# Graph layer 1's weight product in three passes of split halves, with the low half of its input made on VectorE

**Profile.** How to read it: one execution, slowest core, us unless ns; L and a number is a source line. 1 busy time by engine, 2 the same in 40 slices (tenths; PEclk the granted TensorE clock), 3 DMA queues, 4 the chain that set the end, 5 groups by cost and what they waited for, 6 DMA issues and landing times. The chain is left out here.

```text
span 519.7 us, 10173 instructions
## 1 busy us (share of the span) xinstructions
PE 487.4 (94%) x3268; PEld 419.8 (81%) x3268; DVE 387.3 (75%) x914; ACT 372.3 (72%) x783; POOL 289.9 (56%) x390
## 2 busy tenths in 40 slices
PE   5999999889999899999999996979999999999994
PEld 3888888768777798898887785858998899888883
DVE  1478877858778757777676787377988899889883
ACT  1577877777557656666755654478899999999993
POOL 1246666652333323322321447455899999999865
PEclk9999999999999999999999998879999999999998
DMA  5611110000000000000000000000121112111102
GB/s 141 186 40 53 52 40 1 2 21 1 0 0 1 1 1 3 0 2 0 1 0 2 0 22 20 0 21 23 42 62 42 42 58 66 43 42 43 37 28 61
DMA packets 29972, 15.60 MB, mean 30 GB/s; under 512 B 960, under 2 KB 29920, under 8 KB 29920
## 3 DMA queue, kind: packets, MB, share of 16 engines
q1 hardware_dynamic: 29424, 14.62, 9.6%
q10 hardware_dynamic: 496, 0.34, 0.3%
HBM read 10.76 MB, written 4.19 MB: 29 GB/s over the span
## 5 line engine op out<-in xcount | busy, mean ns | idle before, releaser
L591 ACT ACTIVATE late<-bank,gate_bias 128x512 f32<-128x512 f32 (+1 forms) x252 | 144.7, 638 | 40.1 <-PE bank L963 36.2
L480 POOL TENSOR_TENSOR seq_lo<-late,seq_hi 128x512 fp32r<-128x512 f32 (+1 forms) x36 | 44.8, 1244 | 105.2 <-DVE seq_hi L757 98.1
L909 PE MATMUL bank<-seq_lo,wih_hi 128*128 128x512 f32 (+1 forms) x252 | 94.0, 373 | 4.0 <-POOL seq_lo L499 4.0
L904 PE MATMUL bank<-seq_hi,wih_hi 128*128 128x512 f32 (+1 forms) x252 | 95.9, 381 | 0.0
L905 PE MATMUL bank<-seq_hi,wih_lo 128*128 128x512 f32 (+1 forms) x252 | 93.9, 373 | 0.0
L597 ACT ACTIVATE late<-late 128x512 f32<-128x512 f32 (+1 forms) x72 | 41.9, 582 | 59.7 <-DVE late L743 33.6
L650 ACT ACTIVATE late<-late,neg_max 128x128 f32<-128x128 f32 x256 | 81.5, 394 | 3.9 <-DVE neg_max L860 2.6
L480 POOL TENSOR_TENSOR state_lo<-late,state_hi 128x512 fp32r<-128x512 f32 (+1 forms) x36 | 43.5, 1209 | 72.5 <-DVE state_hi L757 70.5
L752 DVE SCALAR_TENSOR_TENSOR late<-late 128x512 f32<-128x512 f32 (+1 forms) x72 | 52.9, 735 | 31.3 <-ACT late L597 24.0
L739 DVE SCALAR_TENSOR_TENSOR late<-late 128x512 f32<-128x512 f32 (+1 forms) x72 | 58.4, 812 | 16.4 <-ACT late L591 15.8
L1082 PEld LDWEIGHTS bank<-early,late 128*128 128x128 f32 x512 | 63.4, 192 | 2.5 <-issue 1.0
(11 more groups left out here) (95 smaller groups left out, 994.8 us busy)
## 6 DMA issues: line engine op xcount, KB each, us to landing
early<-in_x SPq DMA_DIRECT2D x32, 256.0 KB, 2.6
out_x<-late SPq DMA_DIRECT2D x15, 256.0 KB, 2.2
early<-in_L_gnn_Wih SPq DMA_DIRECT2D x1, 768.0 KB, 5.3
early<-in_L_gnn_Whh SPq DMA_DIRECT2D x1, 768.0 KB, 7.0
early<-in_L_gnn_Wih SPq DMA_DIRECT2D x1, 256.0 KB, 3.0
wqkv<-in_L_gnn_W ACTq DMA_DIRECT2D x1, 192.0 KB, 4.5
out_x<-late SPq DMA_DIRECT2D x1, 192.0 KB, 2.1
w<-in_L_gnn_Wg ACTq DMA_DIRECT2D x1, 64.0 KB, 2.1
```

The lines of the kernel that those rows point to most:

```text
L480: nc.gpsimd.tensor_tensor(lo, shaped(state[:, s.stream], s.p), hi.bitcast(F32), ALU.subtract).then_inc(state_lo_made, 1)
L591: nc.scalar.activation(gates[:, s.stream, gate, 0:COLS[s.p]], bank[:, gates_at(s, pair) + gate, 0:COLS[s.p]], ACT.Tanh, bias=gate_bias[:, ...
L904: nc.tensor.matmul(dst, hi, x_hi, start=start, stop=False)
L909: return nc.tensor.matmul(dst, hi, x_lo, start=False, stop=stop)
```

**Old kernel.**

| what | value |
|---|---|
| median of 3 runs | 520.8 us (516.08 to 521.05) |
| profiled execution, its own time | 521.41 us |
| profiled execution, span | 519.7 us |
| mean granted clock of TensorE | 0.979 |
| busy over the span | PE 487.4 (94%), DVE 387.3 (75%), ACT 372.3 (72%), POOL 289.9 (56%) |
| 10 to 20 us, busy of 10 us | PE 9.90, DVE 4.24, ACT 4.00, POOL 1.99 |
| 40 to 50 us, busy of 10 us | PE 10.00, DVE 7.68, ACT 8.70, POOL 5.74 |
| 80 to 90 us, busy of 10 us | PE 10.00, DVE 8.52, ACT 7.75, POOL 5.75 |
| last H0 product (group 15, turn 16) starts | 89.85 us |

**Reference program.**

```python
# x: (64, 128, 128), adj: (128, 128), Wg0: (128, 128)
h = relu(einsum('ts,bsh->bth', adj, x @ Wg0 + bg0))      # computed as (adj @ x) @ Wg0 + adj @ bg0
h = relu(einsum('ts,bsh->bth', adj, h @ Wg1 + bg1))
for p in range(1, 5):                                    # windows of p steps
    last = lstm_last(Wih[p-1], Whh[p-1], bih[p-1], bhh[p-1], windows(h, p))
    h[:, last index of each window] = last
x = layernorm(x + h)
x = layernorm(x + attention(x, W, adj))
```

**Change tried.** H0's weight product is made from halves. ScalarE's read-out of AX now writes the rounded high half `ax_hi`; VectorE then reads the same PSUM bank and subtracts it, which gives `ax_lo`. The weights are split once, the high half by VectorE, the low half by GpSimd. AX's bank is free, and H0's input is complete, when `ax_lo` has been made. On TensorE the two setup products of turn 1 now stand ahead of that turn's AX. The tiles in `early` move together by the five banks that `ax_sb` and the rest leave.

```diff
+        w0_hi = sb("w0_hi", [D, D], F32R)
+        w0_lo = sb("w0_lo", [D, D], F32R)
...
+        ax_hi = sb("ax_hi", [D, 2, GC], F32R)
+        ax_lo = sb("ax_lo", [D, 2, GC], F32R)
...
# GpSimd, ahead of the turns
+            pool.wait_ge(w0_hi_made, 1)
+            nc.gpsimd.tensor_tensor(w0_lo[:], w0[:], w0_hi[:].bitcast(F32), ALU.subtract).then_inc(w0_lo_made, 1)
             pool.wait_ge(wqk_hi_made, 1)
...
# ScalarE, in each turn
-                    nc.scalar.activation(ax_sb[:, g.ring(2)], bank[:, AX], ACT.Copy).then_inc(ax_out, 1)
+                    nc.scalar.activation(ax_hi[:, g.ring(2)], bank[:, AX], ACT.Copy).then_inc(ax_out, 1)
...
# VectorE, in the setup
             nc.vector.tensor_tensor(b_sum[:], b_in[:, 0], b_in[:, 1], ALU.add).then_inc(bsum_made, 1)
+            nc.vector.tensor_copy(w0_hi[:], w0[:]).then_inc(w0_hi_made, 1)
             dve.wait_ge(setup_mm, 2)
...
# VectorE, in each turn
                     nc.vector.tensor_tensor(by_graph(u_sb[:, g.ring(2, -2)]), by_graph(bank[:, U]), rows_of(b1_rows[:], GB),
                                             ALU.add).then_inc(u_out, 1)
+                if exists(g):
+                    dve.wait_ge(ax_out, seen(g.times(1, 1)))
+                    dve.wait_ge(h0_made, seen(g.times(1, -1)))
+                    nc.vector.tensor_tensor(ax_lo[:, g.ring(2)], bank[:, AX], ax_hi[:, g.ring(2)].bitcast(F32),
+                                            ALU.subtract).then_inc(ax_lo_made, 1)
                 if exists(g, 5):
                     state_of(first_lstm_step(g, 5))
...
# TensorE, in each turn
-                if exists(g):
-                    if g.number == 0:
-                        pe.wait_ge(setup_out, 1)
-                    pe.wait_ge(x_in[g.ring(2)], transfers(g))
-
-                    pe.wait_ge(ax_out, seen(g.times(1, 0)))
-                    per_graph(AX, x_tile[:, g.ring(2)], adj_t[:], ax_made)
                 if g.number == 1:
                     pe.wait_ge(weights_in, 16 * WEIGHT_LOADS)
                     nc.tensor.matmul(bank[:, 5, 0:T], b0_rows[:], adj_t[:], start=True, stop=True).then_inc(setup_mm, 1)
                     pe.wait_ge(bsum_made, 1)
                     nc.tensor.transpose(bank[:, 6, 0:SKIPS * 4], b_sum[:], ident[0:SKIPS * 4, 0:SKIPS * 4]).then_inc(setup_mm, 1)
+                if exists(g):
+                    if g.number == 0:
+                        pe.wait_ge(setup_out, 1)
+                    pe.wait_ge(x_in[g.ring(2)], transfers(g))
+
+                    pe.wait_ge(ax_lo_made, seen(g.times(1, 0)))
+                    per_graph(AX, x_tile[:, g.ring(2)], adj_t[:], ax_made)
                 if exists(g, 1):
-                    pe.wait_ge(ax_out, seen(g.times(1, 0)))
+                    if g.number == 1:
+                        pe.wait_ge(w0_lo_made, 1)
+                    pe.wait_ge(ax_lo_made, seen(g.times(1, 0)))
                     pe.wait_ge(h0_biased, seen(g.times(1, -1)))
-                    nc.tensor.matmul(bank[:, H0], w0[:], ax_sb[:, g.ring(2, -1)], start=True, stop=True).then_inc(h0_made, 1)
+                    product(bank[:, H0], w0_hi[:], w0_lo[:], ax_hi[:, g.ring(2, -1)], ax_lo[:, g.ring(2, -1)], True,
+                            True).then_inc(h0_made, 1)
```

More of the change, by code:

```diff
@@ L138, in gnn_lstm_attention @@
         eps = sb("eps", [128, GB])
-        early = sb("early", [128, 28 * BANK])
+        ax_hi = sb("ax_hi", [D, 2, GC], F32R)
+        ax_lo = sb("ax_lo", [D, 2, GC], F32R)
+        early = sb("early", [128, 23 * BANK])
         late = sb("late", [128, 18 * BANK])
@@ L148, in gnn_lstm_attention @@
         x_tile = part(early, 0, 2)
[L149 to L155, removed]
+        h0_pre = part(early, 2, 1)
+        h0 = part(early, 3, 2)
+        u_sb = part(early, 5, 2)
+        h1 = part(early, 7, 2)
+        w_nat = early[:, 9 * BANK:16 * BANK]
+        w_half = part(early, 16, 7)
         gates = late[:, 0:8 * BANK].rearrange("p (s g c) -> p s g c", s=2, g=4)
@@ L217, in gnn_lstm_attention @@
         ax_out = counter("ax_out")
+        ax_lo_made = counter("ax_lo_made")
+        w0_hi_made = sem("w0_hi_made")
+        w0_lo_made = sem("w0_lo_made")
         h0_made = counter("h0_made")
@@ L930, in lstm_step @@
                     if s.stream == 0:
-                        pe.wait_ge(ax_out, seen(NG))
+                        pe.wait_ge(ax_lo_made, seen(NG))
                         pe.wait_ge(h0_biased, seen(NG))
```

**Effect.** The kernel now needs 0.76% more time.

| | before | after |
|---|---|---|
| median | 519.4 us (11 runs, 515.96 to 521.05) | 522.57 us (11 runs, 522.01 to 526.06) |
| profiled execution, its own time | 521.41 us | 526.06 us |
| profiled execution, span | 519.7 us | 524.3 us |

The ratio is 1.0076, 95% interval 1.0048 to 1.0105: about 3.9 us slower (0.0076 x 519.4; the two medians lie 3.2 us apart). With eight more runs the median of before came down from 520.8 to 519.4 us. Both profiled executions are slow ones of their kernel: that of after is the slowest of its eleven, that of before took longer than any of its eleven.

The account below looks back on a forecast made before the run. The prediction took TensorE to bound the kernel from turn 4 of the graph stage on. It summed 520.8 - 2.2 (passes) + 2.9 (start) + about 0.8 = 522.3 us, range 517.5 to 526.5.

Parts of the forecast that it names:

- Three passes save 0.17 us a turn, about 2.2 us in 13 turns.: H0's product on TensorE: 0.69 us instead of 0.86, over the 13 turns that the LSTM step fills.
- The start pays 2.9 us for the waits.: Early turns: AX waits for the previous turn's low half, behind VectorE's setup and additions; turn 4's AX 2.9 us later.
- The two later gaps: TensorE's start, after the AX of turns 1 and 2: two more gaps of 1 to 1.4 us open.
- TensorE's full rate may come later, up to 2 us.: Start: TensorE's rise to full rate may come some microseconds later, costing up to 2 us more.
- the 0.8 of the sum: The last addend of the forecast time, about 0.8 us, added after the 2.9 us for the start.
- The worst case: Start: gaps hold TensorE at half rate until turn 4, whose AX starts 8.2 us late; 526.8 us; slower: chance 0.20.
- VectorE's additional 0.69 us a turn is hidden.: Steady turns: VectorE's new PSUM instruction ends some 1.8 us before the next AX wants the bank, so should be hidden.
- The sum: Whole kernel: 520.8 - 2.2 + 2.9 + about 0.8 = 522.3 us; chance 0.75 within 1%.

Follow-up runs that it names:

- the second one of the change: The changed kernel as it is, nothing altered, executed once more with its trace: 524.36 us (one run).

**Why the prediction held, and where its sum did not.**

The main cause: the start of the graph stage is late. AX of a turn may not overwrite its PSUM bank, nor H0 start, until VectorE has made the low half of the AX before, and in turns 1 to 4 VectorE makes it only behind the setup and behind the b0 and u additions, which wait for TensorE themselves. TensorE waits 1.29, 1.47, 0.62 and 0.58 us for it in these turns; before, it waited once, for 0.78 us. With halves for the first four groups alone, and whole float32 products behind them, the kernel took 1.0073 of the time before and its first LSTM pass came 3.64 us late. With whole products for these groups alone it took 0.9997. The change: 1.0076, about 3.9 us. With the low half moved ahead of the additions in the first turns the ratio falls to 1.0026 (0.9997 to 1.0056), the first LSTM pass is 1.46 us late, and the waits of turns 2 and 3 go from 1.47 and 1.03 us to 0.29 and none. Turn 1's wait stays (1.28 us): there the low half stands behind VectorE's setup, which begins when the bias rows have arrived, and AX starts 2.31 us after that.

Step by step:

- **Three passes save 0.17 us a turn, about 2.2 us in 13 turns.** The mechanism holds, the size was slightly high: 0.15 us a turn, 1.66 us over the 11 H0 products between the first LSTM pass and H0 of turn 16 (66.03 us before, 64.37 after), and the same within 0.05 us in each kernel that has the later turns in halves.
- **The start pays 2.9 us for the waits.** Right in kind, a little low: 3.64 us at the first LSTM pass where the full rate came early. Turn 1's AX fell at 10.54 us (10.9 forecast), turn 2's at 15.34 (15.4). The two later gaps, forecast at 1 to 1.4 us, were 0.62 and 0.58 us in this trace, 1.04 and 0.58 in the second one of the change.
- **TensorE's full rate may come later, up to 2 us.** TensorE begins at half its rate (AX takes 2.05 us instead of 1.05). In the two traces of the change the full rate came at about 21.5 and 19 us, against 13 before, and the first LSTM pass was 5.58 and 5.06 us late. With only the first four groups in halves, the same TensorE instructions up to there, it came before 15.7 us and the lag was 3.64. So the late rise cost 1.9 and 1.4 us in the two traces of the change, within the 2 us forecast, and need not come at all. Whether the 0.8 of the sum is its mean, no run shows. The worst case, the half rate up to turn 4, did not come.
- **VectorE's additional 0.69 us a turn is hidden.** This step failed. It looked at the next turn's AX, which indeed did not wait while the pipeline was full, and not at the rest of VectorE's list, which the low half pushes back. It also went by VectorE's 7.7 us of 10 at 40 to 50 us; at 80 to 90 us, where lateness counts, it was already busy for 8.52. VectorE went from 39.73 to 48.55 us busy in 50, partly for the new instruction (0.69 us in each turn), for the rest mostly for a longer cell product (the LSTM step's first elementwise product), 1.60 instead of 1.23 us on average. It fell about 2 us behind TensorE: its addition of b0 to H0 of turn 16 came 3.05 us behind the start of that H0, before 1.06, and the weight load of that H0 had to wait 0.29 us for the low half. In turns 17 to 19 no AX and no H0 are left to fill TensorE's time, the graph stage ends with VectorE's casts, and from H0 of turn 16 to the last of them 15.4 us pass instead of 13.7. These 1.7 us are all that the three passes had gained. With the low half narrowed to 64 of 512 columns, and the first four groups as whole products, this stretch takes 13.8 us and the kernel is at 0.9962 (0.9930 to 0.9994).
- **The sum.** Forecast: -2.2 + 2.9 + 0.8 = 1.5 us slower. Measured in parts, from single traces: 3.6 to 5.6 at the start, -1.7 in the steady turns, +1.7 behind them, so 3.6 to 5.6; measured as a whole 3.9 (2.5 to 5.5; by the medians 3.2). The forecast slowdown lies below that interval. That the time, 522.57 us, is so near the 522.3 of the forecast is luck: the median before, taken as 520.8, came out 1.4 us lower over more runs, which made up for most of what the sum lacked. The change stayed within 1%, as forecast to be likeliest, though the interval reaches 1.0105.

Why the cell product became longer, by the traces: before, in the turns without a weight matrix to round, VectorE waited for ScalarE ahead of it and then started just before GpSimd's subtraction (0.81 to 0.82 us); in the turns with one it started behind GpSimd and took 1.75. In the change it mostly has no such wait, starts while GpSimd is busy in both kinds of turn, and takes 1.65 to 1.77 once the pipeline is full. Timeline before, 40 to 51 us:

```profile
43.55 0.82 DVE L739 SCALAR_TENSOR_TENSOR late<-late 128x512 f32<-128x512 f32 x1 [0.87 <-ACT late L591]
43.77 1.73 POOL L499 TENSOR_TENSOR seq_lo<-early,seq_hi 128x512 fp32r<-128x512 f32 x1
...
49.40 1.45 POOL L499 TENSOR_TENSOR seq_lo<-early,seq_hi 128x512 fp32r<-128x512 f32 x1
49.65 1.75 DVE L739 SCALAR_TENSOR_TENSOR late<-late 128x512 f32<-128x512 f32 x1
```

After, 42 to 53 us:

```profile
48.84 1.30 POOL L488 TENSOR_TENSOR seq_lo<-late,seq_hi 128x512 fp32r<-128x512 f32 x1 [2.08 <-DVE seq_hi L768]
49.03 1.66 DVE L750 SCALAR_TENSOR_TENSOR late<-late 128x512 f32<-128x512 f32 x1
...
50.10 1.73 POOL L509 TENSOR_TENSOR seq_lo<-early,seq_hi 128x512 fp32r<-128x512 f32 x1
```

The product of 49.03 ends at 50.69, 0.55 us after GpSimd's subtraction (48.84 + 1.30 = 50.14), so it seems to have done its work only then. The Trainium skill, "SBUF — State Buffer", section "SBUF: two separate sides", says that a VectorE operation with two SBUF inputs and a GpSimd operation that reads SBUF exclude each other: the one that starts first has the ports, the other is blocked for that whole instruction. The trace agrees in both cases, 0.82 us when it came first and 1.66 when it came second; no run here took GpSimd's work away to show it by itself.

What stays open: what decides the moment of TensorE's rise, and how much of the 3.9 us it is in an average execution. The medians of the whole change and of the kernel with only its start in halves agree (522.57 and 522.62 us), although the traces of the first show a late rise and the trace of the second an early one.

**What to carry to other kernels.**

When a second reader is put on a PSUM bank, follow the release of that bank through the reader's own instruction order, first of all in the turns where the pipeline fills and little work is there to cover the wait; here the place in the order, more than the 0.69 us, made the cost (the first LSTM pass 1.46 us late with the low half first, 3.64 and more with it last). An engine that is pushed to 97% busy hides the work only until the pipeline drains: look where the stage's last result comes from, and charge the lateness there. In a stage of 20 turns a gain of 0.15 us a turn can't pay for a start that is 3.6 us later.

**What the runs showed of the hardware.**

TensorE begins at the lower of its two levels: AX takes 2.05 us, and passes of 512 columns start 0.43 us apart (1.2 GHz) instead of 0.23. The granted clock of the profile reads 1.00 for this stretch in every trace, so only the passes' own spacing shows it. The rise came between about 12 and 14 us in the three executions with the old start, which keep TensorE busy with short gaps (0.78 us the longest behind the first AX), and at about 14 to 21.5 us in the five executions with the new start, where the gap of turn 2 was up to 1.47 us; two executions of one and the same kernel gave 19 and 21.5. The Trainium skill, "TensorE: Matmul & The Clock Gate", section "What's actually happening", says that activity releases a throttled default state and that the point of transition varies from run to run, for which it gives ±500 ns. The traces agree with the low start and with the varying point, but not with the size: 19 and 21.5 us are some 2.5 us apart.
